# Shared group 0 in three-term split products, its weights split from pair step 10 on, raw expert weights loaded later

**Profile.** One profiled execution on the slowest core, in us unless ns is written; L12 is line 12 of the kernel. 1 busy time (PEld: TensorE's weight loads), 2 busy tenths in 40 slices (PEclk: granted clock), 3 DMA queues, 4 the chain that ended last, 5 costly groups with the idle time before them and its releaser, 6 DMA issues.

```text
span 451.8 us, 8726 instructions
## 1 busy us (share of the span) xinstructions
PE 436.0 (97%) x2412; PEld 320.8 (71%) x2412; DVE 282.6 (63%) x936; ACT 230.4 (51%) x551; POOL 253.6 (56%) x328
## 2 busy tenths in 40 slices
PE   7899999999999999889999999999999999999996
PEld 3555555665655564435888889999999999888885
DVE  3689998899899845287723364444444444139775
ACT  5457776666777625552123336665566656331220
POOL 3346666656566516606677349988877400067770
PEclk9989999999999969999999999999999999999999
DMA  6246655556653220023996579999998642258993
GB/s 229 93 124 235 203 176 177 185 171 225 194 181 121 106 81 38 33 94 139 334 364 239 188 295 309 308 325 311 314 331 304 207 161 107 91 149 262 298 302 120
DMA packets 41453, 91.75 MB, mean 203 GB/s; under 512 B 5056, under 2 KB 5184, under 8 KB 41408
## 3 DMA queue, kind: packets, MB, share of 16 engines
q1 hardware_dynamic: 33984, 61.84, 40.4%
q0 software_dynamic: 7424, 29.37, 19.6%
HBM read 49.77 MB, written 41.42 MB: 202 GB/s over the span
## 4 chain that ended last, share of the span: by engine, by line
PE 75%; POOL 7%; DVE 6%; issue 4%; DMA 3%; ACT 3%; DVEq 0%; SPq 0%; ACTq 0%; POOLq 0%
PE bank L536 38%; PE bank L584 6%; POOL x_slots L1381 6%; PE bank L766 4%; PE bank L668 4%; PE bank L548 3%; PE bank L564 3%; PE bank L556 3%; PE bank L666 3%; PE bank L645 2%; DMA x_slots<-spare,pos_i 2%; PE bank L597 2%; PE bank L689 2%; PE bank L674 1%; PE bank L788 1%
## 5 line engine op out<-in xcount | busy, mean ns | idle before, releaser
L536 PE MATMUL bank<-ring,xgT_hi 128*128 x376 | 69.4, 282 | 0.8 <-DVE xgT_lo L1163 0.8
L536 PEld LDWEIGHTS bank<-ring,xgT_hi 128*128 128x128 f32 x376 | 61.0, 189 | 4.9 <-issue 1.2
L536 PE MATMUL bank<-ring,xgT_lo 128*128 x188 | 53.0, 282 | 0.0
L1163 DVE TENSOR_TENSOR xgT_lo<-bank,xgT_hi 128x512 fp32r<-128x512 f32 x47 | 32.4, 691 | 32.2 <-ACT xgT_hi L944 30.6
L1408 POOL DMA_INDIRECT x2T<-y_rows,pos_i x16 | 16.5, 1033 | 43.7 <-DMA y_rows<-const_sb 39.1
L536 PE MATMUL bank<-tokens_hi,shgu_hi 128*128 128x512 f32 x96 | 37.4, 390 | 0.0
L536 PE MATMUL bank<-tokens_hi,shgu_lo 128*128 128x512 f32 x96 | 37.4, 389 | 0.0
L536 PE MATMUL bank<-x2T_lo,shgu_hi 128*128 128x512 f32 x96 | 37.4, 389 | 0.0
L1253 DVE TENSOR_TENSOR act_both<-bank,silu_sb 128x128 f32<-128x128 f32 x47 | 13.7, 291 | 36.5 <-ACT silu_sb L949 36.5
L536 PEld LDWEIGHTS bank<-ring,xgT_lo 128*128 128x128 f32 x188 | 35.7, 190 | 0.0
L949 ACT ACTIVATE silu_sb<-bank 128x128 f32<-128x128 f32 x47 | 13.0, 278 | 43.3 <-PE bank L536 43.3
(11 more groups left out here) (181 smaller groups left out, 1137.2 us busy)
## 6 DMA issues: line engine op xcount, KB each, us to landing
x_slots<-x2T SPq DMA_DIRECT2D x47, 256.0 KB, 3.3
x2T<-x_slots SPq DMA_DIRECT2D x39, 256.0 KB, 4.5
x2T<-w_experts POOLq DMA_DIRECT2D x8, 768.0 KB, 6.8
spare<-w_experts POOLq DMA_DIRECT2D x8, 768.0 KB, 7.3
y_rows<-xg_sb SPq DMA_DIRECT2D x24, 256.0 KB, 4.2
y_rows<-const_sb SPq DMA_DIRECT2D x23, 256.0 KB, 3.4
resid<-x SPq DMA_DIRECT2D x16, 256.0 KB, 2.8
arena<-ctx SPq DMA_DIRECT2D x16, 256.0 KB, 3.0
```

What stands on the lines that cost most here:

```text
L536: last = mm(ps, a[i], b[k], start=start and n == 0, stop=stop and n == len(terms) - 1)
L1163: tt(dst, src, hi.bitcast(F32), ALU.subtract).then_inc(done, 1)
```

**Old kernel.**

| | us |
|---|---|
| median of 3 runs | 454.35 (454.26 to 454.91) |
| profiled execution, own time | 453.6 |
| span of the profile | 451.8 |
| TensorE (PE) busy | 436.0 (97%) |
| VectorE (DVE) busy | 282.6 (63%) |
| ScalarE (ACT) busy | 230.4 (51%) |
| GpSimd (POOL) busy | 253.6 (56%) |
| chain that ended last, share by engine | PE 75%, POOL 7%, DVE 6%, issue 4%, DMA 3%, ACT 3% |

**Task.**

```
x = x + autocorrelation(layernorm(x), ctx, ctx)     # FFT correlation, top 8 lags, softmax, gather
x2 = layernorm(x)                                   # 2048 tokens x 512
gu_s = x2 @ shared_w_gate_up.T                      # 512 -> 2*512
g_s, u_s = split(gu_s, 2)
shared_out = (silu(g_s) * u_s) @ shared_w_down.T
logits = x2 @ gate_w.T                              # 16 experts, top 2, softmax
moe_out = sum over the 2 chosen experts of weight * down(silu(gate(x2)) * up(x2))
out = x + moe_out + shared_out
```

**Patch.** Group 0's gate and up halves become three-term split products. The f32 instruction `shared_half` is replaced by `first_block_hi` (both weight halves times hi tokens: 8 passes for 4 blocks) and `first_block_lo` (hi weights times lo tokens: 4 passes), placed in steps 15 to 18 and after them. For that, ScalarE casts the four token tiles of group 0 in step 15 into the space of `xgT_hi` and `xgT_lo`, and VectorE and GpSimd subtract two tiles each. The shared weights' halves, which ScalarE and GpSimd made in steps 15 (2 blocks), 16 (3) and 17 (3), are made one block a step in steps 10 to 17. The lo halves of the down weights and of the first two activation blocks move from VectorE to GpSimd, ahead of the scatters. GpSimd loads the first two raw expert weights ahead of row 10 and not of row 6. SyncE no longer waits for group 0's products before it loads rows 4 and on. Cut to its core:

```diff
+FIRST_WEIGHTS = 10
+RAW_TURN = 10
...
-        xgT_hi, xgT_lo = (sb(n, [P, 2 * D], F32R) for n in ("xgT_hi", "xgT_lo"))
+        xgT_both = sb("xgT_both", [P, 4 * D], F32R)
+        xgT_hi, xgT_lo = (xgT_both[:, i * 2 * D:(i + 1) * 2 * D] for i in range(2))
+        first_tokens_hi = xgT_both
...
                 if t == ROWS_LOW:
-                    sp.wait_ge(sh_up_psum, SB)
                     sp.wait_ge(weights_lo_ready, 2 * SB)
...
                 if n == PAIRS:
-                    shared_half(0, 0, 0, range(2, KB))
+                    first_block_hi(0, 1)
...
                 if n == PAIRS + 1:
-                    shared_half(0, 0, 1, range(2, KB))
-                    shared_half(0, 1, 0, range(2))
+                    first_block_lo(0, 1)
+                    first_block_hi(1, 0)
                 if n == PAIRS + 2:
-                    shared_half(0, 1, 0, range(2, 3))
+                    first_block_lo(1, 0)
...
-                if n == PAIRS - 1:
-
-                    pe.wait_ge(shgu_loaded, 16 * 2 * SB)
-                    pe.wait_ge(x2T_ready, GT)
-                    shared_half(0, 0, 0, range(2))
...
+                if n == PAIRS - 1:
+                    first_block_hi(0, 0)
                 if n == PAIRS:
-                    shared_half(0, 0, 1, range(2))
+                    first_block_lo(0, 0)
...
+            def first_block_hi(m, part, blocks=range(KB)):
+
+                ps, done, read = bank_of(0, m, part)
                 if 0 in blocks:
-                    wait(pe, read, g * SB + m + part - 1)
+                    pe.wait_ge(first_tokens_hi_ready, GT)
+                    pe.wait_ge(weights_lo_ready, 2 * m + part + 1)
+                    wait(pe, read, m + part - 1)
                 for c in blocks:
                     col = c * 2 * SHARED + part * SHARED + m * P
-                    last = mm(ps[:, :].rearrange("p (t n) -> p t n", t=GT), shgu_sb[:, col:col + P], shared_tokens(g, c),
-                              start=c == 0, stop=c == KB - 1)
-                if KB - 1 in blocks:
-                    last.then_inc(done, 1)
+                    hi = first_tokens_hi[:, :].rearrange("p (t c n) -> p c t n", t=GT, c=KB)[:, c]
+                    for k in range(2):
+                        mm(ps[:, :].rearrange("p (t n) -> p t n", t=GT), shgu_halves[k][:, col:col + P], hi,
+                           start=c == 0 and k == 0, stop=False, skip_group_check=True)
+
+            def first_block_lo(m, part):
+
+                ps, done, read = bank_of(0, m, part)
+                if m == 0 and part == 0:
+                    pe.wait_ge(first_tokens_lo_ready, GT)
+                for c in range(KB):
+                    col = c * 2 * SHARED + part * SHARED + m * P
+                    last = mm(ps[:, :].rearrange("p (t n) -> p t n", t=GT), shgu_hi[:, col:col + P], shared_tokens(0, c, x2T_lo),
+                              start=False, stop=c == KB - 1, skip_group_check=True)
+                last.then_inc(done, 1)
...
-            shared_half(0, 1, 0, range(3, KB))
-
             pe.wait_ge(logits_ready, router_steps(PAIRS + 2))
-            shared_half(0, 1, 1)
+            first_block(1, 1)
+            first_block(2, 0)
             pe.wait_ge(chosen_ready, 1)
...
-            shared_half(0, 2, 0)
-            shared_half(0, 2, 1)
-            shared_half(0, 3, 0)
-            shared_half(0, 3, 1)
+            first_block(2, 1)
+            first_block(3, 0)
+            first_block(3, 1)
             pe.wait_ge(down_lo_ready, SB)
...
+                if n == PAIRS - 1:
+                    act.wait_ge(ctx_rest_psum, PAIRS)
+                    for t in range(GT):
+                        copy(first_tokens_hi[:, t * D:(t + 1) * D], tile_of(x2T, t)).then_inc(first_tokens_hi_ready, 1)
                 if live(n, -2):
...
-                if n == PAIRS - 1:
+                if n == FIRST_WEIGHTS:
                     act.wait_ge(shgu_loaded, 16 * 2 * SB)
-                    weights_hi(0, 2)
-                if n == PAIRS:
-                    weights_hi(2, 5)
-                if n == PAIRS + 1:
-                    weights_hi(5, 8)
+                if FIRST_WEIGHTS <= n < FIRST_WEIGHTS + 2 * SB:
+                    weights_hi(n - FIRST_WEIGHTS, n - FIRST_WEIGHTS + 1)
...
-            shared_silu(0, 1)
-            split_tokens_hi(1)
             act.wait_ge(shd_loaded, 16 * SB)
             for m in range(SB):
                 down_weights_hi(m)
+            shared_silu(0, 1)
             split_act_hi(0, 0)
+            split_tokens_hi(1)
...
+                if n == PAIRS - 1:
+                    for t in range(2):
+                        dve.wait_ge(first_tokens_hi_ready, t + 1)
+                        tt(tile_of(x2T_lo, t), tile_of(x2T, t), first_tokens_hi[:, t * D:(t + 1) * D].bitcast(F32), ALU.subtract).then_inc(first_tokens_lo_ready, 1)
...
+            shared_multiply(0, 1)
             dve.wait_ge(counts_psum, 1)
...
-            shared_multiply(0, 1)
-
             then(stt(e_start[:, :], e_start[:, :], float(P), e_before[:, :], ALU.mult, ALU.subtract))
+            shared_multiply(0, 2)
...
             nc.vector.tensor_copy(pos_i[:, :], pos_f[:, :]).then_inc(pos_ready, 1)
-            shared_multiply(0, 2)
-            split_act_lo(0, 0)
-            split_act_lo(0, 1)
-            for m in range(SB):
-                down_weights_lo(m)
+            dve.wait_ge(act_lo_ready, 2)
             split_act_lo(0, 2)
...
+                if FIRST_WEIGHTS <= n < FIRST_WEIGHTS + 2 * SB:
+                    weights_lo(n - FIRST_WEIGHTS, n - FIRST_WEIGHTS + 1)
                 if n == PAIRS - 1:
-                    weights_lo(0, 2)
-                if n == PAIRS:
-                    weights_lo(2, 5)
-                if n == PAIRS + 1:
-                    weights_lo(5, 8)
+                    for t in range(2, GT):
+                        rest(tile_of(x2T_lo, t), tile_of(x2T, t), first_tokens_hi[:, t * D:(t + 1) * D],
+                             first_tokens_lo_ready, first_tokens_hi_ready, t + 1)
...
+            for m in range(SB):
+                cols = slice(m * D, (m + 1) * D)
+                rest(shd_lo[:, cols], shd_sb[:, cols], shd_hi[:, cols], down_lo_ready, down_hi_ready, m + 1)
+            for m in range(2):
+                cols = slice(m * D, (m + 1) * D)
+                rest(by_tile(act_halves[1][:, cols]), act_of(0, m), by_tile(act_halves[0][:, cols]), act_lo_ready, act_hi_ready, m + 1)
...
-                if t == PAIRS // 2 - 2:
+                if t == RAW_TURN:
                     pool.wait_ge(sh_up_psum, SB)
                     for i in range(ROWS_LOW):
                         pool.wait_ge(rows_scattered[i], 16 * CHOICES)
```

More of the change, by code:

```diff
@@ L385, in build @@
         tokens_hi_ready, tokens_lo_ready = sem("tokens_hi_ready"), sem("tokens_lo_ready")
+        first_tokens_hi_ready, first_tokens_lo_ready = sem("first_tokens_hi_ready"), sem("first_tokens_lo_ready")
         weights_hi_ready, weights_lo_ready = sem("weights_hi_ready"), sem("weights_lo_ready")
@@ L680, in shared_tokens, with bank_of @@
                 return cols.rearrange("p (t c n) -> p c t n", t=GT, c=KB)[:, c]
-            def shared_half(g, m, part, blocks=range(KB)):
-                ps, done, read = ((gate_bank(g, m), sh_gate_psum, sh_silu), (up_bank(g, m), sh_up_psum, sh_act_ready))[part]
+            def bank_of(g, m, part):
+                return ((gate_bank(g, m), sh_gate_psum, sh_silu), (up_bank(g, m), sh_up_psum, sh_act_ready))[part]
+            def first_block_hi(m, part, blocks=range(KB)):
+                ps, done, read = bank_of(0, m, part)
@@ L694, in split_half, with first_block @@
+            def first_block(m, part):
+                first_block_hi(m, part)
+                first_block_lo(m, part)
             def split_half(g, m, part):
-                ps, done, read = ((gate_bank(g, m), sh_gate_psum, sh_silu), (up_bank(g, m), sh_up_psum, sh_act_ready))[part]
+                ps, done, read = bank_of(g, m, part)
                 pe.wait_ge(read, g * SB + m + part - 1)
@@ L1173, in split_act_lo @@
                      act_lo_ready, act_hi_ready, g * SB + m + 1)
-            def down_weights_lo(m):
-                cols = slice(m * D, (m + 1) * D)
-                rest(shd_lo[:, cols], shd_sb[:, cols], shd_hi[:, cols], down_lo_ready, down_hi_ready, m + 1)
+            shared_multiply(0, 1)
             dve.wait_ge(counts_psum, 1)
```

**Forecast.** The prediction took the last scatter's landing to bound the experts' start. Scatters at -2.9 us and the pairs' tail at +0.5 gave -2.4 us, perhaps some tenths more from earlier row loads: 451.5 us, range 449.3 to 454.2.

**Effect.** Change in run time: +0.84%.

| | before | changed |
|---|---|---|
| median, us | 454.22 (452.07 to 455.02, 10 runs) | 457.40 (455.56 to 460.02, 10 runs) |
| ratio, 95% interval | 1 | 1.0084 (1.0057 to 1.0111) |
| profiled execution: own time, span | 453.6, 451.8 | 458.76, 456.9 |

The account below looks back on a forecast made before the run.

Parts of the forecast that it names:

- What counts is when the last scatter lands.: From 205 us to the first expert product, the chain runs through GpSimd's 32 scatters of token rows, not through TensorE.
- A half costs 2.8 us and not 3.44, but that is filler and TensorE will wait.: Shared group 0: about 5 us of TensorE given back, but ahead of the experts TensorE will wait there instead.
- Raw weights at the tenth row: -2.9 us.: GpSimd's scatters: the first rows have landed by the tenth row, so its 2.9 us standstill before raw loads goes.
- The tail of the pairs, +0.5 us: Steps 15 to 17: casts and passes ahead of step 15's product add 4.0 us; work removed leaves together +0.5 us.
- a chunk of 1.7: Step 15: the 1.7 us chunk ahead of the copy at 169.53 goes, set against the +4.0 us.
- the further 1.8 us: Tail: 0.9 us goes at the end of step 16, and 0.9 us as two weight casts leave ScalarE in step 17.
- The casts and subtractions that move into steps 10 to 14 fit the idle time.: Steps 10 to 14: the moved casts should fit the idle time of ScalarE and GpSimd.
- The strongest way to a slower kernel: Steps 10 to 14: casts and subtractions do not fit, lengthening each step about 1 us, to 456.5 us; slower 0.13.

**Why the prediction was wrong.**

The forecast was 451.5 us and 0.76 for a faster kernel; measured were 457.4 us against 454.2, 0.84% slower (0.57 to 1.11%).

The loss has two causes of about the same size, some 0.5 points of the ratio each; taken away together they bring back 1.11 points, more than the 0.84 that were lost.

The first cause is a part of the change for which the forecast's sum had no term: six subtractions of 128 x 512 moved from VectorE to GpSimd, into the stretch in which VectorE works out the scatter positions. Their results are wanted late, so the move looks free. But while GpSimd runs them VectorE's instructions are held: a cast of 128 x 32 takes 1.33 us in place of 0.19, a pair of compares 1.78 us in place of 0.76, a scan 1.62 us in place of 0.69, and the way from the first maximum to the positions takes 17.1 us in place of 13.6. That way decides when the scatters start. In the old kernel the move alone costs 1.31% (0.69 to 1.93%, four runs). In the changed kernel, with zeros written in place of the subtractions, which leaves the lo parts that they make out of the products, the way takes 13.7 us and the time is 455.4 us, 0.31% above the old kernel (-0.01 to 0.63%), 0.53 points below the changed one. The Trainium skill, page "SBUF — State Buffer", section "SBUF: two separate sides", calls the SBUF port pair that VectorE and GpSimd share "an exclusive lock, not a bandwidth split", held for the whole instruction. The trace agrees where it can be read: the held cast ends at 199.13 us, 0.04 us behind the end of the subtraction that ran beside it.

Not all of the 3.5 us on that way is the hold. The change also put more work of TensorE ahead of the product that counts the tokens: 24 passes, two halves of the shared expert, in place of one and a quarter. In the trace of the changed kernel, at a granted clock of 0.71, they ended together with VectorE's held compares. In two traces without the hold (the subtractions put back on VectorE; zeros in their place and eight passes of the tail moved) they ran at 0.77 and 0.80, the way took 15.2 and 15.1 us, and VectorE waited 2.1 and 2.0 us for that product; 13.7 us came with the zeros alone, where they ran at 1.00. By these traces some 2 of the 3.5 us are the hold's alone and some 1.5 us are TensorE's. No run moves these passes, so the second part is read from traces and not tested; the forecast had no term for it either.

Point by point:

- "What counts is when the last scatter lands." Right. The last one landed at 257.7 us against 254.5, and the experts' start moved with it. With 16 products of no use, which kept TensorE at full clock in its wait ahead of the experts, the time did not fall (458.9 us).
- "A half costs 2.8 us and not 3.44, but that is filler and TensorE will wait." Right on both: eight passes took 1.86 us at full clock, so twelve take 2.8 us, and TensorE waited 3.8 us for the first slot tile.
- "Raw weights at the tenth row: -2.9 us." Mis-sized. The stretch of 8.06 us that was read held the issue of five scatters and not of four, and the wait in the old trace is 1.9 us:

```profile
POOL x2T L1368 <- DMA x_slots<-spare,pos_i: 1.9, 1, 1.9
```

  The wait is gone; from the positions to the last scatter the stretch fell from 46.2 to 44.3 us, 1.9 us. In the old kernel with only the subtractions moved, and the raw loads still at the sixth row, it is 43.8 us, so the place of the loads is not shown to be what shortened it.
- "The tail of the pairs, +0.5 us: +4.0 for the casts and passes ahead of the attention output, -3.5 from chunks that go." This is the step that failed by its size, and the second cause of the loss. The tail is the way from the last gate product of step 14 to the first maximum of the routing. The eight passes stand ahead of an urgent product of TensorE and wait there 2.9 us for the token casts. Moved to the head of the next step, those eight passes bring the time down from 457.4 to 455.0 us; the ratio falls by 0.50 points, about 2.3 us, where the forecast had 0.5. The wait was put into the sum; what was set against it did not make up for it in the times. Set side by side, the two traces show a tail of 40.5 and 40.7 us, as if the wait were free. But the trace of the old kernel spent 162 to 167 us at half clock (0.51), so its chunk ahead of that place took 3.6 us:

```profile
162.00:167.00 5.00, 5.00 (x13) 2.46 (x14) 0.34 (x1) 1.53 (x8) 0.88 (x4) 0.51 0.00 0
```

  The old kernel with only the subtractions moved, which stand behind this tail, ran there at full clock, and its tail is 37.3 us. Against that the tail grew by 3.4 us, where the forecast had 0.5: up to the attention output of step 15 by 3.7 us, where the terms give 2.3 (4.0 less a chunk of 1.7), and of the further 1.8 us that were to come back 0.3 did. With the eight passes moved the tail is 37.7 us.

- "The casts and subtractions that move into steps 10 to 14 fit the idle time." Right: from the first gate product of step 6 to the last of step 14 both kernels take 79.9 us.
- The strongest way to a slower kernel was put into those steps (456.5 us). The time, 457.4 us, came near it for another reason, so that was luck.

With both costs taken away the rest of the change stands at 452.7 us, ratio 0.9973 (0.9943 to 1.0003). The two costs are some 5 us. What is left is a gain of 0.27%, under half of the 2.85 us that were forecast; the interval does not set it apart from none, and that it comes from the scatters is not shown.

Two things are open. One is TensorE's clock as a whole: the mean granted clock of a run was 0.966 to 0.980 in the ten runs of the changed kernel and 0.977 to 0.992 in 23 runs of the old one, and with both costs taken away 0.969 to 0.985. How much of the loss comes by way of the clock is not taken apart. The other is the start of the run. In all six traces with the changed program's order of TensorE the gate product of step 6 stands at 72.7 to 73.2 us; in the trace of the old kernel at 70.9 and in the old one with the subtractions moved at 71.8. The granted clock is below full at different times in the first 30 us, and no run takes that apart.

**What to carry to other kernels.**

Work whose result is wanted late is not free on an engine whose instructions hold those of the engine on the critical chain: ask what VectorE does while GpSimd runs, and look for equal shapes with longer durations and no wait beside them. When such a hold is taken away, ask what bounds the chain next; here it was TensorE, some 1.5 us behind. An in-order engine pays for the place of an instruction: eight passes that could run a step later cost 0.5% because they stood ahead of an urgent product and waited for their operands there. One pair of traces can hide such a cost when the other trace happens to spend the same place at half clock; a run that undoes the one part tells it.

**What the runs showed of the hardware.**

A short VectorE instruction beside a GpSimd subtraction of 1.25 to 1.3 us was held up to about that subtraction's end: a cast of 0.19 us took 1.33 us and ended 0.04 us behind it, a scan of 0.69 us took 1.62 us and ended 0.55 us behind it. The index searches ahead of it, which ran beside the same subtractions, were not held (171 ns on average against 169 ns). TensorE's granted clock fell after waits of 2.9 us (0.81 over 167 to 173 us), 2.1 us (0.50 over 193 to 198 us) and 3.8 us (0.60 over 258 to 266 us) in the changed kernel; keeping it full through the last of these did not lower the time.
